# Four idle cores that copy a buffer 20 times instead of 23, beside four working cores

### What does this kernel compute?

```python
def _L0_gnn_ref(x, adj, W, b):
    EPS = 1e-08
    deg = adj.sum(axis=1)
    dis = (deg + EPS) ** (-0.5)
    a_norm = dis[:, None] * adj * dis[None, :]
    h = a_norm @ x
    return h @ W.T + b
h = jnp.maximum(_layernorm(x, axis=-1), 0.0)
x = x + _L0_gnn_ref(h, adj, L0_gnn_W, L0_gnn_b)
return x
```

### Which lines change?

The number of passes of the even cores is 20 instead of 23. Nothing else differs, and the instructions of the odd cores are the same.

```diff
 CORES = 8
 WORKERS = 4
-IDLE_PASSES = 23
+IDLE_PASSES = 20
 N = 8192
```

### Where does the old version spend its time?

One profiled execution on the slowest core, in us unless ns is written; L12 is line 12 of the kernel. 1 busy time (PEld: TensorE's weight loads), 2 busy tenths in 40 slices (PEclk: granted clock), 3 DMA queues, 4 the chain that ended last, 5 costly groups with the idle time before them and its releaser, 6 DMA issues.

```text
span 739.1 us, 119 instructions; the slowest of 8 cores (707.6 to 739.1 us)
## 1 busy us (share of the span) xinstructions
DVE 29.9 (4%) x1; ACT 692.9 (94%) x24; POOL 0.2 (0%) x4
## 2 busy tenths in 40 slices
DVE  2930000000000000000000000000000000000000
ACT  0069999999999999999999999999999999999999
POOL 0000000000000000000000000000000000000000
DMA  0000000000000000000000000000000000000000
GB/s 5 0 0 0 0 0 0 0 0 0 0 0 0 0 0 0 0 0 0 0 0 0 0 0 0 0 0 0 0 0 0 0 0 0 0 0 0 0 0 0
DMA packets 10, 0.10 MB, mean 0 GB/s; under 512 B 0, under 2 KB 0, under 8 KB 0
## 3 DMA queue, kind: packets, MB, share of 16 engines
HBM read 0.00 MB, written 0.00 MB: 0 GB/s over the span
## 4 chain that ended last, share of the span: by engine, by line
ACT 94%; DVEq 5%; issue 1%; ACTq 0%
ACT at L699 94%; DVEq L688 5%; DVEq L320 0%; ACT L699 0%; ACTq L698 0%
## 5 line engine op out<-in xcount | busy, mean ns | idle before, releaser
L699 ACT ACTIVATE at<-at 128x35840 f32<-128x35840 f32 x23 | 691.6, 30069 | 2.0
L699 ACT ACT_TABLE_LOAD x1 | 1.3, 1283 | 43.9 <-DVE at L693 43.9
L693 DVE MEMSET at<- 128x35840 f32 x1 | 29.9, 29925 | 13.9 <-issue 13.9
L182 POOL MEMSET const-bfloat16-1.0<- 128x1 bf16 x1 | 0.1, 102 | 0.0
L182 POOL MEMSET const-uint8-127<- 128x1 uint8 x1 | 0.1, 102 | 0.0
L182 POOL MEMSET const-float32-1.0<- 128x1 f32 x1 | 0.1, 99 | 0.0
L182 POOL MEMSET const-float32-0.0<- 128x1 f32 x1 | 0.1, 98 | 0.5 <-issue 0.5
```

The source lines that it names most:

```text
L182: nc = bass.Bass("TRN2", target_bir_lowering=False)
L693: nc.vector.memset(everything, 0.0).then_inc(fills_ready, 1)
L699: nc.scalar.activation(everything, everything, ACT.Copy).then_inc(fills_ready, 1)
```

### How long did it take before?

| | us |
|---|---|
| time, median of 3 runs | 740.54 (740.35 to 740.97) |
| the profiled execution's own time | 740.67 |
| span of its slowest core (core 2, an even one) | 739.1 |
| spans of the even cores 0, 2, 4, 6 | 738.7, 739.1, 738.9, 738.9 |
| spans of the odd cores 1, 3, 5, 7 | 709.0, 709.4, 709.4, 707.6 |
| ScalarE busy on core 2 | 692.9 |
| TensorE busy on core 3 | 538.7 |
| mean DMA rate on core 3 | 397 GB/s |

### Faster or slower?

The edit saved 3.9% of the run time.

| | before | after |
|---|---|---|
| time, median | 740.75 us (740.35 to 741.18) | 711.64 us (710.86 to 712.25) |
| profiled execution's own time | 740.67 us | 711.78 us |
| spans of the even cores | 738.7 to 739.1 us | 648.2 to 648.5 us |
| spans of the odd cores | 707.6 to 709.4 us | 708.7 to 710.4 us |

The ratio is 0.9606, 95% interval 0.959 to 0.9623: the kernel is 29.1 us faster. (The time of before is the median of all its runs beside the changed kernel, one more than in the table ahead of the prediction.)

What follows compares the result with a forecast made beforehand. The even cores' copies bound the kernel at 739.1 us; removing 90.5 us leaves the workers to set the end at 709.4 us, plus 1.6 us beyond the span: 711.0 us, range 708.5 to 717 us.

Steps and rivals of the forecast that it cites:

- The size of what was removed: On the even cores: three copies of 30.07 us and their waits go, 90.5 us, so they end near 648.6 us.
- How much of it counts: Across all cores: only the first 29.7 us count, then workers set the end at 709.4 us; about 61 us are shadowed.
- The 1.6 us between the span and the time: Profiled execution 740.67 us against longest span 739.1 us; the 1.6 us more is added to 709.4, giving 711.0 us.
- The tail of the workers beside ended neighbours: Workers from 649 to 709 us, bound by TensorE at clock 1.00: no gain above a microsecond and no loss.
- the strongest danger: In the workers' tail, silent neighbours halve the clock; 55.7 us of TensorE work double, about 767 us; chance of slower 0.04.

### Why was the prediction right?

**The main cause.** The time is that of the slowest of eight cores. With 23 copies the four even cores, which compute nothing, ended at 739.1 us and the working cores at 709.4 us; with 20 copies the even cores end at 648.2 us and the working ones at 708.7 to 710.4 us, and the time fell from 740.75 to 711.64 us. Two experiments show which side sets it. With 22 copies, both sides level at 708 to 709 us, the kernel took 711.11 us, the full gain for one copy. With the workers' last products cut, it took 702.22 us beside 20 copies and 740.53 us beside 23.

**The size of what was removed: right.** The forecast took three copies at 30.07 us and their waits, 90.5 us; the span of an even core fell by 90.9 us. (It called the span one fill, 23 copies and 2.0 us of waits, which is 723.5 of 739.1 us. The rest lies almost all ahead of the fill and around the table load, 13.9 and 1.3 us, and hardly changes with the number of copies.) The line to read it from was the group of the copies, whose mean doesn't depend on their number: 30069 ns with 23, 30070 ns with 20. The Trainium skill, page "ScalarE: Activation LUTs", section "What ACT_TABLE_LOAD costs", gives such an instruction 186 ns and 0.833 ns for each element of a partition, which makes an estimate of 30.04 us for 35840 elements; the trace agrees with 30.07 us, and a copy over one partition instead of 128 takes the same (30068 ns).

**How much of it counts: right.** The forecast let only the distance to the workers count, 739.1 - 709.4 = 29.7 us, and put 61 us in their shadow; 29.1 us were measured. It predicted 711.0 us, against 711.64. This step is taken from the spans of all cores, and the page of the slowest core alone would not have shown it: there the chain of waits holds nothing but copies.

**The 1.6 us between the span and the time: right.** The forecast added to the longest span what lay between it and the time before, 740.67 - 739.1 us. In the profiled execution after it is 711.78 - 710.4 = 1.4 us. The forecast was 0.6 us too low mostly because of the worker that happens to be last: 709.4 us was the longest worker span in the profile of before, and core 5 has 710.4 us now. The longest worker span varies from 709.4 to 710.9 us between the four executions after.

**The tail of the workers beside ended neighbours: the outcome was right, but not for the reason given.** For the last 60 us the workers run beside even cores that have ended. The forecast argued that no semaphore ties the workers to the even cores, that the granted clock was 1.00 in the tail and could only stay, and named as the strongest danger that the chip would halve TensorE's clock there (767 us). The clock did stay: 0.98 over the last 60 us, and the last products took the same 21.60 us. But ended neighbours do reach a worker, on another way, through its reads, and later. With 1 copy, so that the even cores ended at 75 us, one worker read at 308 GB/s instead of 416 from 170 to 430 us, and the kernel took 778.79 us. With 10 copies (end at 347 us) the low reads began between 440 and 450 us, and it took 770.90 us. Both onsets lie 99 to 100 us behind the end of the even cores (175 and 446 us). With 20 copies such an onset would fall at about 648 + 99 = 747 us, an estimate, more than 35 us after the workers have ended, and in the kernel with 20 copies no worker is late. The forecast was safe because of this distance, which no row of the kernel before could show, and not because the two halves of the program are independent. On this point it was lucky.

**What stays open.** What happens some 100 us after the end of the even cores isn't in the trace: their records end with their programs. It is not the data that they no longer move: with copies over one partition, which hold the even cores in the program until 708.6 us, the kernel took 712.29 us and no worker was late. The affected worker was always one of four, core 5 in all four executions on one chip and core 7 in all four on the other, so a full account also needs a reason for that choice. Nor do the runs tell which of the four even cores it depends on, as they always ended together. The Trainium skill, page "HBM Reference", section "Specifications (TRN2)", says that the two cores of a pair share the bandwidth of their memory, that a core which streams alone reads at about 425 GB/s, and that each gets about 358 when both stream. The undisturbed workers agree with the first figure, at 416 to 422 GB/s. The disturbed one averaged 308 GB/s over 260 us and fell to 168 GB/s from 330 to 340 us, below the second, and its DMA engines were busy for a smaller share of the time (0.84 against 1.02), not a larger one. An even sharing with a second stream on the neighbour would not explain that alone. No run here tells who else used the memory or the DMA engines, and between 10 and 20 copies the number at which the loss begins wasn't measured.

### What carries over to other kernels?

Where cores do different work, ask for the span of every core before reading the page of the slowest: a change on the core that ends last is worth the distance to the next group and no more, here 29 of 91 us. Padding that seems pure waste may stand guard over something: 23, 22 and 20 copies differ only in who ends last, but 10 and 1 copies made the kernel 4 and 5% slower. So trim such a filler to just under the span of the workers (22 copies, which end level with them, already give the whole gain), and measure any deeper cut for itself; that two branches share no semaphore does not make them independent.

### What did the runs show of the hardware that I had not expected?

- When the even cores end early, one worker of the four loses a quarter of its read rate (308 against 416 GB/s), beginning 99 to 100 us after their end and lasting some 255 to 275 us. The median time to landing of a 1024 KB transfer rises from 13.6 to 17.8 us, and that worker ends 70 us later with 1 copy (779.8 against 709.2 us) and 58 us later with 10 (767.2 against 709.0 us).
- The copy takes as long over 1 partition as over 128 (30068 and 30069 ns), and 22 copies over one partition kept the even cores in the program until 708.6 us as 22 full ones did.
- The granted clock over the whole span is lower on the disturbed worker (0.851 against 0.869 to 0.887 on the others): TensorE is busy for 134.9 of the 260 us of slow reads where its undisturbed sister is busy for 178.3. The lower clock does not explain the delay: the engines that sum the rows wait 69 and 71 us longer for transfers, the row transfers take longer to land (17.8 against 13.6 us), and TensorE's busy time over the whole program is nearly the same on the two cores (533.8 and 528.8 us).
- The disturbed reads are uneven. With 1 copy, 3.7% of the packets take over 600 ns instead of 0.15%, while the median packet of 8 KB takes 309 ns against 313, and the DMA engines' busy share falls to 0.84 against 1.02.
